# Maxima of step 17 placed behind a third of its pairs, and the residual input loaded one step later in each group

### What is the reference?

```python
dots = jnp.einsum('bthd,bsd->bths', qi, ki)
idx_scores = (jax.nn.relu(dots) * wi[:, :, :, None]).sum(axis=2)
masked_scores = jnp.where(causal[None], -jnp.inf, idx_scores)
_, top_idx = jax.lax.top_k(masked_scores, K)            # K = 128
allow = zeros(b, s, s).at[..., top_idx].set(True)
scores = jnp.einsum('bthd,bshd->bhts', q, k) / sqrt(DK)  # 16 heads of 16
attn = softmax(where(allow, scores, -inf), axis=-1)
out = jnp.einsum('bhts,bshd->bthd', attn, v) @ w_o.T
x = x + out                                             # the residual input is x
x = x + ffn(layernorm(x))                               # three coupling cycles
```

### What does the change do?

In step 17 the places of the 16 maxima run from 0.35 to 1 in place of 0 to 1, so that the first one comes behind 13 pairs in place of 2. Step 16 keeps its 0.6. The load of `xg` is issued in the third step of a group and not in the second.

```diff
+RELOAD_MAX = 0.35
...
-        late = LATE_MAX if a and u == self.first_tile(u) else 0.0
+        late = (LATE_MAX if u == NT else RELOAD_MAX) if u in (NT, NT + 1) else 0.0
         rest = [(late + (1 - late) * (i + 0.5) / len(maxima), e) for i, e in enumerate(maxima)]
         rest += [((i + 0.3) / (len(pairs) - first), e) for i, e in enumerate(pairs[first:])]
...
-                    if a and a[1] == 1:
+                    if a and a[1] == 2:
                         if a[0]:
                             sp.wait_ge(x2_out, 16 * a[0])
                         sp.dma_start(xg[:], xb[a[0] // NG, :, a[0] % NG * GT:(a[0] % NG + 1) * GT, :]).then_inc(x_in, 16)
```

### Where does the old version spend its time?

How to read it: one execution, slowest core, us unless ns; L and a number is a source line. 1 busy time by engine, 2 the same in 40 slices (tenths; PEclk the granted TensorE clock), 3 DMA queues, 4 the chain that set the end, 5 groups by cost and what they waited for, 6 DMA issues and landing times. The chain is left out here.

```text
span 2218.7 us, 28650 instructions
## 1 busy us (share of the span) xinstructions
PE 1757.0 (79%) x8844; PEld 659.0 (30%) x8844; DVE 1580.5 (71%) x3338; ACT 1451.1 (65%) x2602; POOL 710.8 (32%) x1098
## 2 busy tenths in 40 slices
PE   7993456787788888887887768787888889958995
PEld 4552112232223222232223223222322232223332
DVE  6662667877887888855776787789678868755455
ACT  3441888877766768475787887767577738834441
POOL 5663334433543451032442443355334000000000
PEclk9996558879988999998998888999899999988997
DMA  3548420000000000013225000000000000011002
GB/s 114 178 117 159 65 35 29 10 21 20 10 10 21 18 19 19 3 28 48 39 39 110 10 11 27 21 11 1 30 1 1 1 9 13 1 59 38 0 1 76
DMA packets 81738, 78.88 MB, mean 36 GB/s; under 512 B 10369, under 2 KB 77569, under 8 KB 81457
## 3 DMA queue, kind: packets, MB, share of 16 engines
q1 hardware_dynamic: 81584, 77.05, 14.9%
HBM read 47.87 MB, written 28.57 MB: 34 GB/s over the span
## 5 line engine op out<-in xcount | busy, mean ns | idle before, releaser
L856 DVE CUSTOM_DVE_ANT_0 work<-ring,work 128x1024 bf16<-128x1024 f32 (+7 forms) x768 | 670.4, 909 | 167.3 <-PE ring L1275 155.8
L1057 ACT ACTIVATE prob<-ring 128x1024 f32<-128x1024 f32 (+3 forms) x552 | 475.8, 884 | 297.8 <-PE ring L1201 294.9
L1199 PE MATMUL ring<-Q,K 99*128 99x512 bf16 (+3 forms) x1280 | 436.2, 371 | 77.0 <-ACT prob L1057 27.8
L1275 PE MATMUL ring<-K,Q 96*128 96x512 bf16 (+3 forms) x1264 | 363.0, 377 | 138.1 <-DVE mx L856 54.9
L1018 POOL TENSOR_TENSOR sc<-sc,relu 128x512 f32<-128x512 f32 (+3 forms) x234 | 270.7, 1157 | 321.8 <-DVE relu L845 204.2
L1201 PE MATMUL ring<-maskT,hide 128*128 128x512 fp8e4 x960 | 348.1, 371 | 0.0
L1143 ACT ACTIVATE unread<-sc,small 128x256 fp8e4<-128x256 f32 (+14 forms) x240 | 301.2, 1255 | 21.7 <-POOL small L982 14.4
L1218 PE MATMUL pO<-prob,V 128*32 128x512 f32 (+3 forms) x2208 | 271.3, 566 | 9.7 <-ACT prob L1057 7.1
L1275 PEld LDWEIGHTS ring<-K,Q 96*128 96x128 bf16 x1264 | 91.7, 100 | 473.3 <-DVE mx L856 191.2
L1199 PEld LDWEIGHTS ring<-Q,K 99*128 99x128 bf16 x1280 | 125.2, 102 | 340.3 <-ACT prob L1057 106.9
L1188 PE MATMUL ring<-kiT,qi_t 64*128 64x512 f32 (+3 forms) x624 | 176.3, 645 | 59.7 <-DMA qi_t<-qi_scratch 33.4
(11 more groups left out here) (185 smaller groups left out, 2405.1 us busy)
## 6 DMA issues: line engine op xcount, KB each, us to landing
qk_parts<-stage SPq DMA_DIRECT2D x16, 768.0 KB, 7.4
K<-qk_parts SPq DMA_DIRECT2D x48, 256.0 KB, 10.0
Q<-qk_parts SPq DMA_DIRECT2D x192, 64.0 KB, 2.4
xn<-x_dram SPq DMA_DIRECT2D x8, 512.0 KB, 7.1
qi_scratch<-qi SPq DMA_DIRECT2D x8, 512.0 KB, 3.1
xg<-x_dram SPq DMA_DIRECT2D x8, 512.0 KB, 4.0
x_scratch<-xg SPq DMA_DIRECT2D x8, 512.0 KB, 3.0
x<-x_scratch SPq DMA_DIRECT2D x8, 512.0 KB, 5.6
```

The costliest lines, as they stand in the source:

```text
L856: dve.tensor_tensor_reduce(out=junk[:, c % 2, 0:w], in0=view(key, w), in1=bias[:, k * PW:k * PW + w], scale=1.0, scalar=-3.0e38, op0=ALU.a ...
L1057: act.activation(prob_at(u, j, p)[:, :, c0:GW], ring[slot][:, :, c0:GW], ACT.Exp, scale=float(DK) ** -0.5).then_inc(taken["exp"], 1)
L1199: mm = pe.matmul(r[:, a, c0:GW], keys(g, h, j * P, P), Q99[g % 2][:, h, c0:GW], start=True, stop=later)
L1275: mm = pe.matmul(r[:, c // 512, 0:cw], Q99[g % 2][0:KR, h, t * P:(t + 1) * P], (first_keys[:, h, :] if u == NT else keys(g, h, k * PW + c, ...
```

### What were the times without the change?

| | before |
|---|---|
| measured time, median of 3 | 2217.16 us (2208.49 to 2231.25) |
| profiled execution | 2220.8 us, span 2218.7 us |
| PE busy (TensorE matmul) | 1757.0 us, 79% |
| DVE busy (VectorE) | 1580.5 us, 71% |
| ACT busy (ScalarE) | 1451.1 us, 65% |
| POOL busy (GpSimd) | 710.8 us, 32% |
| maxima on PE, L1275 | 1264 matmuls, 363.0 us; idle before them 138.1 us |
| scores on PE, L1199 | 1280 matmuls, 436.2 us; idle before them 77.0 us |
| load of `K`, 256 KB each | 48 issues, 10.0 us median to landing |
| load of `xg`, 512 KB each | 8 issues, 4.0 us median to landing |

### What was predicted before the run?

The prediction put the whole 12.69 us key wait of step 17 on the path that sets the end, with PE the fullest engine behind it. Two small terms cancel: 2217.2 - 12.7 = 2204.5 us; predicted 2204 us, between 2191 and 2216 us.

### Did it help?

The kernel needs nearly the same time, 0.46% less.

The kernel took 2211.19 us, the median of ten runs (2200.92 to 2217.16), against 2217.8 us for the kernel before in as many (2208.49 to 2231.25). The ratio is 0.9954 with a 95% interval from 0.9932 to 0.9975. Applied to the 2217.8 us of before that is 10 us faster, with 5.5 to 15 us in the interval; the two medians lie 6.6 us apart.

What follows compares the result with a forecast made beforehand.

Steps and rivals of the forecast that it cites:

- The hole: Start of step 17: PE stands still 12.69 us for the keys; eleven more pairs, about 19 us, should cover it.
- The residual load at zero: Residual input's load, moved a step later: leaves the keys more bandwidth, which no longer counts; zero in every group.
- The sum: Whole kernel: 2217.2 - 12.7 = 2204.5 us, 0.6% faster, the two small terms cancelling.
- at most 1 us: Step 17 behind the hole: 16 maxima crowd at 0.8 a pair, not 0.5; ring slots released later cost this much.
- the clock giving as much: Step 17: granted clock of 0.63 in the hole against 0.93 behind it may give back a microsecond.
- 1.73 us a pair: Rest of step 17: 52 us for the other 30 pairs and all maxima, so about 19 us for eleven pairs.
- The crowded maxima as the strongest way to lose: Step 17: 16 maxima hold ring slots some 0.9 us each, 14 us come back, kernel 2219 us; no chance of its own.
- The range, 2191 to 2216 us: Whole kernel: around 2204 us, wider than the mechanism needs because single runs before spread over 1%.

### Why was the prediction right, and what of its sum was not?

The lengths of steps below are each read from one trace per kernel, from one mark to the next; the mark is the first load of queries that goes out at the end of a step.

**The hole was the gain: right, and this is the main cause.** In step 17 of the kernel before, PE stood still for 12.69 us until the keys of the second batch had landed, and no other engine had more than 2.9 us of work. The change lets eleven more pairs, which need only the old keys, run in that time. The first maximum then came 21.7 us after the keys' issue, where before it had come after 15.7, and found them there. Step 17 went from 66.71 to 56.55 us. With the new order alone, the residual load left where it was, it took 56.66 us. With the old order and the wait taken away (the maxima of that tile then read other keys) it took 56.60 us, and the kernel ran at a ratio of 0.9943 (0.992 to 0.9965), beside 0.9954 (0.9932 to 0.9975) for the change.

**The residual load at zero: right as far as the runs resolve it.** Moved alone, it left the wait at 12.05 us, step 17 at 66.34 us, and the kernel at a ratio of 0.9992 (0.9972 to 1.0012).

**The sum, the whole 12.7 us of the wait with "at most 1 us" coming back and the clock giving as much: this step took the loss too small.** Step 17 gave 10.2 us and steps 17 and 18 together 7.65 us. The timed runs alone do not contradict 12.7 us: they give 10 us, with 5.5 to 15 us in the interval. The prediction reckoned 1.73 us a pair from the 52 us behind the hole, of which 5.65 us lie behind the mark that ends step 17; up to the mark it is 46.5 us for 30 pairs and all 16 maxima, or 1.55 us a pair. The eleven moved pairs took 18.6 us (the first maximum came 26.07 us after the mark, before it would have come after 20.21 less 12.69 us), 1.69 us each, although no maximum ran among them. The keys were covered all the same, but the 19 pairs and 16 maxima that were left took 30.5 us, so that together it is 2.5 us more than the 46.5 us of before. What came back:

- About 2.5 us in step 17, beside a wait that the hole had hidden. ScalarE's first trial in the step waits for GpSimd's trial range, and the exponentials stand behind it. Before, ScalarE waited 1.54 us for it, at a time when PE had nothing to do anyway. Now it waits 2.60 us and PE 3.17 us behind it, and for the next 4.18 us the granted clock was 0.59. Apart from the wait on the keys, PE was idle for 7.20 us in step 17 before and for 9.85 us after, with the same busy time within 0.12 us. With the key wait taken away in the old order the same wait stands there (2.61 us, and PE 3.51 us). That removing it would give the 2.5 us back is not shown: with the trials placed later it went, and a wait of 4.58 us came elsewhere; PE was idle for 9.49 us and step 17 took 55.32 us.
- 0.9 us across the end of step 17. The last maximum has the place 0.98 with the change, the last pair 0.977, so it now runs last; the first exponential of step 18 came 5.73 us after the step's mark in place of 4.81. With the maxima placed from 0.2 on, where the last pair is last again, it came after 5.34 us, so the place of the last maximum is only part of it. From the start of step 17 to that exponential it is 62.28 us after and 71.52 before, 9.2 us gained.
- 1.6 us in the rest of step 18, and this is no fixed cost of the new places. From its first exponential to its end step 18 took 47.89 us with the change and 47.96 us with the new order alone, and 46.28 to 46.33 us in the other six traces. In the two long ones the low clock falls where PE works without a pause (the row below is the change's). Before, it (0.71 to 0.72 from 1074 to 1080 us) fell on a wait of ScalarE for GpSimd, in which PE has time to spare: it was busy for 4.66 of the 6 us. With the trials of step 17 placed later the order of step 18 is the one of the change, yet the low clock (0.66) fell in that wait and the rest of the step took 46.29 us. With the residual load alone moved the clock stayed at 1.00 all through step 18, and that rest took 46.31 us. So the 1.6 us hang on where the low clock falls; why it falls there, no run isolates.

```profile
1071.00:1076.00 5.00, 5.00 (x22) 1.42 (x26) 2.72 (x6) 4.30 (x8) 1.74 (x4) 0.66 1.15 148
```

**The crowded maxima as the strongest way to lose: wrong in its price.** The prediction's rival let each of the 16 maxima hold its ring slot for some 0.9 us until VectorE reads it, 14 us in all. With the maxima in the last 40% of the step, 16 among 12 pairs where the change has 16 among 19, steps 17 and 18 together took 106.92 us, against 110.17 us. VectorE had the room that its busy time showed (34 of 52 us).

**The range, 2191 to 2216 us, was made wide for the spread of single runs: about right for its reason.** The change measured 2211.19 us. Single runs spread by 1% before and by 0.7% after. The two profiled spans differ by 19.8 us, of which 12.7 lie behind step 18, with a different granted clock and the same order of work but for the residual loads. Taking that difference for the effect would have doubled it.

### What carries over to other kernels?

When work that needs nothing new is put in front of a wait, the gain is the wait less the next wait that it had been hiding, so look at what every other engine was waiting for inside the hole. Compare one step between two marks that both traces have, because two spans of one kernel can differ by more than the change is worth. How far the work is moved mattered little here once it covered the landing: 8, 13 or 20 pairs ahead all hid these keys.

### What did the runs show of the hardware that was not expected?

**A GpSimd operation stood still while VectorE cleared.** A GpSimd operation on one element per partition took 0.27 us in the kernel before, inside the hole, and 1.33 us in the changed one, where it began 0.07 us behind a predicated copy of VectorE and ended 0.1 us behind it. In the kernel before, the first such copy of the step stood behind the first maximum and began only at 1020.64 us. The timelines before and after:

```profile
1009.29 0.27 POOL L979 TENSOR_SCALAR small<-small 128x1 f32<-128x1 f32 x1
```

```profile
1009.78 1.30 DVE L866 COPY_PREDICATED prob<-maskT,small 128x1024 f32<-128x1024 uint8 x1 [0.85 <-ACT prob L1058]
...
1009.85 1.33 POOL L980 TENSOR_SCALAR small<-small 128x1 f32<-128x1 f32 x1
...
1012.35 0.61 ACT L1144 ACTIVATE unread<-sc,small 128x384 fp8e4<-128x384 f32 x1 [2.60 <-POOL small L983]
```

This 1.06 us is the whole difference between ScalarE's wait of 1.54 us before and of 2.60 us after. In the old order without the key wait the same operation took 1.32 us, behind the same copy. The Trainium skill, page "SBUF — State Buffer", section "Who interferes with whom", says that a VectorE instruction with two SBUF inputs contends with a GpSimd instruction that reads SBUF, and that the order of issue decides which of the two blocks. The trace agrees: the copy began first and reads the mask and the zero from SBUF, and the small operation lasted as long as it, at 1.33 and 1.30 us.

**The clock was low behind both waits.** In the 12.69 us wait of the kernel before, the granted clock was 1.00 from 1008 to 1010 us and 0.50 from 1011 us on. Behind the wait, matmuls of 512 columns took 0.63 us, and some 4 us later 0.38 us, the two levels of 1.2 and 2.4 GHz:

```profile
1020.04 0.63 PE L1199 MATMUL ring<-Q,K 99*128 99x512 bf16 x1
1020.47 0.63 PE L1201 MATMUL ring<-maskT,hide 128*128 128x512 fp8e4 x1
...
1024.21 0.38 PE L1201 MATMUL ring<-maskT,hide 128*128 128x512 fp8e4 x1
```

The Trainium skill, page "TensorE: Matmul & The Clock Gate", section "HAM oscillation — how this bites in real kernels", describes TensorE falling to the lower clock in a wait for DMA and starting the next piece of work cold. The trace agrees for this wait. In the 3.17 us wait of the changed kernel the granted clock stayed at 1.00, and behind it the matmuls were slow too (granted clock 0.59 for 4.18 us). So hiding the long wait didn't save the slow stretch, and of the microsecond that the prediction counted for it PE's busy time in step 17 shows 0.12 us (46.82 before, 46.70 after).

**Identical work spreads.** The part ahead of step 17 is the same in all eight traces of this case but for when the residual loads go out, and took 994.2 to 1000.8 us.
